# Layer 2 of a graph network: radial basis in place in two distance buffers, one chunk ahead

## The diff under test

The separate distance tile goes. Two tiles `rbf0` and `rbf1` take turns: distances land in one and are squared and exponentiated in place. SyncE loads the distances of chunks 0 and 1 ahead, and after that those of chunk c + 2 once all z blocks of chunk c are made; before, chunk c + 1 was loaded once Square of chunk c had read its distances. In its program ScalarE now computes the basis of chunk c + 1 ahead of the Silus of chunk c. Each Silu waits for its own w block of the chunk before rather than for all seven. The last turn is written out apart on ScalarE.

```diff
-            dist = ph.sb("dist", [51, JC * P])
-            rbf = ph.sb("rbf", [51, JC * P])
+            rbf = [ph.sb(f"rbf{z}", [51, JC * P]) for z in range(2)]
...
             if layer == 2:
-                load_dist(0)
+                load_dist(0, 0)
+                load_dist(1, 1)
...
-                    if layer == 2 and not (final and q == BUFS - 1):
-                        sp.wait_ge(dist_used, i * BUFS + q + 1)
+                    if layer == 2 and not (final and q >= BUFS - 2):
+
+                        sp.wait_ge(z_ready, i * TB + (q + 2) * NB)
                         sp.sem_inc(waited, 1)
-                        load_dist(i * BUFS + (q + 1))
+                        load_dist(q, i * BUFS + (q + 2))
...
-            with act.Fori(0, TURNS) as i:
+            def basis(i, q):
+
+                z, n = q % 2, i * BUFS + q
+                act.wait_ge(dist_in[z], i * (BUFS // 2 * 16) + (q // 2 + 1) * 16)
+                act.activation(rbf[z][:, :], rbf[z][:, :], ACT.Square, bias=k.rbf_bias[0:51, 0:1], scale=k.rbf_scale[0:51, 0:1]).then_inc(squared, 1)
+                act.wait_ge(squared, n + 1)
+                act.activation(rbf[z][:, :], rbf[z][:, :], ACT.Exp, scale=-50.0).then_inc(rbf_ready, 1)
...
                     if layer == 2:
-
-                        act.wait_ge(dist_in, n * 16 + 16)
-
-                        act.wait_ge(z_ready, n * NB + NB)
-                        act.activation(rbf[:, :], dist[:, :], ACT.Square, bias=k.rbf_bias[0:51, 0:1], scale=k.rbf_scale[0:51, 0:1]).then_inc(dist_used, 1)
-                        act.wait_ge(dist_used, n + 1)
-                        act.activation(rbf[:, :], rbf[:, :], ACT.Exp, scale=-50.0).then_inc(rbf_ready, 1)
-
-                        act.wait_ge(w_ready, n * NB + NB)
+                        if not (final and q == BUFS - 1):
+                            basis(i if q < BUFS - 1 else i + 1, (q + 1) % BUFS)
+
                         for b in range(NB):
+
+                            act.wait_ge(w_ready, n * NB + b + 1)
                             act.wait_ge(z_ready, n * NB + b + 1 + NB)
                             act.activation(u[:, b * 512:(b + 1) * 512], ring(zps, q * NB + b), ACT.Silu).then_inc(u_ready, 1)
+
+            if layer == 2:
+                basis(0, 0)
+            with act.Fori(0, TURNS - 1) as i:
+                turn(i, False)
+            turn(TURNS - 1, True)
```

More of the change, by code:

```diff
@@ L941, in edge_phase @@
             wps = ph.ps("wps", [P, 2048])
-            dist_in, dist_used = ph.sem("dist_in"), ph.sem("dist_used")
-            rbf_ready = ph.sem("rbf_ready")
+            dist_in = [ph.sem(f"dist_in{z}") for z in range(2)]
+            squared, rbf_ready = ph.sem("squared"), ph.sem("rbf_ready")
             z_ready, u_ready, w_ready, w_used = (ph.sem(x, credit=NB) for x in ("z_ready", "u_ready", "w_ready", "w_used"))
@@ L970, in load_chunk, with load_dist @@
                     sp.dma_start(eft[z][:, :], a["edge_attr_16_T"][:, bass.ds(c * (JC * P), JC * P)]).then_inc(attr_in[z], 16)
-            def load_dist(c):
-                sp.dma_start(dist[:, :], a["dist_T"][0:1, bass.ds(c * (JC * P), JC * P)].to_broadcast([51, JC * P])).then_inc(dist_in, 16)
+            def load_dist(q, c):
+                sp.dma_start(rbf[q % 2][:, :], a["dist_T"][0:1, bass.ds(c * (JC * P), JC * P)].to_broadcast([51, JC * P])).then_inc(dist_in[q % 2], 16)
             for q in range(BUFS):
@@ L1141, in _, with turn @@
         def _(act):
-            with act.Fori(0, TURNS) as i:
+            def basis(i, q):
[4 more added lines that the diff above has]
+                act.activation(rbf[z][:, :], rbf[z][:, :], ACT.Exp, scale=-50.0).then_inc(rbf_ready, 1)
+            def turn(i, final):
                 for q in range(BUFS):
@@ L1220, in z_block @@
                         def z_block(b):
-                            pe.matmul(ring(zps, q * NB + b), k.fw1[:, :], rbf[:, b * 512:(b + 1) * 512], start=True, stop=True).then_inc(z_ready, 1)
+                            pe.matmul(ring(zps, q * NB + b), k.fw1[:, :], rbf[q % 2][:, b * 512:(b + 1) * 512], start=True, stop=True).then_inc(z_ready, 1)
                         pe.wait_ge(rbf_ready, n + 1)
```

## The computation

```python
rbf = jnp.exp(-(distances[:, None] - centers) ** 2 / (2.0 * width * width))
cut = 0.5 * (jnp.cos(jnp.pi * distances / CUTOFF) + 1.0) * (distances <= CUTOFF)
W = (jax.nn.silu(rbf @ fw1 + fb1) @ fw2 + fb2) * cut[:, None]
messages = (h[src] @ pw + pb) * W
agg = jax.ops.segment_sum(messages, dst, num_segments=num_atoms)
return h + (jax.nn.silu(agg @ mw1 + mb1) @ mw2 + mb2)
```

## The kernel as it stood

| what | value |
|---|---|
| median time | 11363.92 us |
| profiled execution, span | 11371.2 us |
| layer 2 edge stage, first gather to the last copy of VectorE | 6536.44 to 8601.1 us |
| first and last of its 1568 gathers on GpSimd | 6536.44 and 8505.93 us |
| GpSimd from 6640 to 8500 us: idle for anything but its own issue | 0 us, each idle stretch at most 0.3 us |
| VectorE there, waiting for w blocks, 6700 to 8500 us | 720.2 us |
| ScalarE there, waiting for distances, 6700 to 8500 us | 479.8 us |
| granted TensorE clock there | 0.56 to 0.61 of full speed |

### Its profile

How to read it: one execution, slowest core, us unless ns; L and a number is a source line. 1 busy time by engine, 2 the same in 40 slices (tenths; PEclk the granted TensorE clock), 3 DMA queues, 4 the chain that set the end, 5 groups by cost and what they waited for, 6 DMA issues and landing times. The chain is left out here.

```text
span 11371.2 us, 101250 instructions
## 1 busy us (share of the span) xinstructions
PE 5469.1 (48%) x25095; PEld 4417.6 (39%) x25095; DVE 6116.0 (54%) x14809; ACT 2311.7 (20%) x3979; POOL 8105.1 (71%) x7075
## 2 busy tenths in 40 slices
PE   3025555555256555555552277777674333333320
PEld 2025555555245444444442244444343333333320
DVE  7837777777565445445442745455443344444446
ACT  2001111111133233233231133333332100000002
POOL 0577777777568888888888077777774577777774
PEclk7557777777555555555555555566656555555555
DMA  6735554555245555555554534344331233333332
GB/s 256 287 128 175 173 177 167 170 175 177 79 106 97 92 84 86 93 84 85 94 84 45 185 113 130 119 125 124 122 117 50 68 105 111 105 111 105 111 104 66
DMA packets 599284, 1388.89 MB, mean 122 GB/s; under 512 B 172180, under 2 KB 427414, under 8 KB 548358
## 3 DMA queue, kind: packets, MB, share of 16 engines
q0 software_dynamic: 401696, 474.45, 22.7%
q1 hardware_dynamic: 189198, 805.66, 20.3%
q10 hardware_dynamic: 8064, 105.98, 2.3%
HBM read 750.29 MB, written 635.28 MB: 122 GB/s over the span
## 5 line engine op out<-in xcount | busy, mean ns | idle before, releaser
L1027 POOL DMA_INDIRECT e_row<-tab,e_sidx x3136 | 3142.9, 1002 | 1233.9 <-issue 955.1
L1340 POOL DMA_INDIRECT by_src<-e_sums,e_to x1568 | 2498.7, 1594 | 531.7 <-issue 415.2
L1027 POOL DMA_INDIRECT e_row<-tab0s,e_sidx x1568 | 1674.9, 1068 | 479.1 <-issue 477.7
L1126 DVE SCALAR_TENSOR_TENSOR e_row<-e_row,e_kb 128x132 f32<-128x132 f32 (+1 forms) x4536 | 1617.7, 357 | 162.3
L1187 PE MATMUL e_eT<-ident,e_row 128*128 128x128 f32 x3136 | 712.0, 313 | 1394.0 <-DMA e_row<-tab0s,e_sidx 1394.0
L1213 PE MATMUL e_scp<-wet,e_eft 16*128 16x4 f32 x3136 | 677.5, 350 | 1448.0 <-DMA e_eft<-in_edge_attr_T 1448.0
L1471 PE MATMUL e_sps<-e_f,e_same 128*128 128x128 f32 x3136 | 764.9, 426 | 1141.7 <-issue 1094.0
L1213 PEld LDWEIGHTS e_scp<-wet,e_eft 16*128 16x128 f32 x3136 | 672.8, 328 | 1452.8 <-issue 748.1
L1471 PEld LDWEIGHTS e_sps<-e_f,e_same 128*128 128x128 f32 x3136 | 702.1, 329 | 1183.6 <-issue 1120.6
L880 DVE SCALAR_TENSOR_TENSOR e_f<-e_f,e_kb 128x132 f32<-128x132 f32 x3024 | 1079.2, 357 | 108.7
L1187 PEld LDWEIGHTS e_eT<-ident,e_row 128*128 128x128 f32 x3136 | 552.0, 221 | 1397.9 <-issue 1397.9
(11 more groups left out here) (279 smaller groups left out, 8007.2 us busy)
## 6 DMA issues: line engine op xcount, KB each, us to landing
rows<-e_row SPq DMA_DIRECT2D x112, 1904.0 KB
e_f<-spread SPq DMA_DIRECT2D x112, 1848.0 KB, 7.6
spread<-zero_rows ACTq DMA_DIRECT2D x56, 1848.0 KB
rows<-e_row SPq DMA_DIRECT2D x56, 1792.0 KB
e_attr<-in_edge_attr_T SPq DMA_DIRECT2D x56, 896.0 KB, 11.2
e_row<-tab,e_sidx POOLq DMA_INDIRECT x3136
by_src<-e_zero SPq DMA_DIRECT2D x98, 480.0 KB
n_part<-by_src SPq DMA_DIRECT2D x98, 448.0 KB, 5.9
```

Source lines behind the costliest of these rows:

```text
L1027: pool.indirect_dma_start(R[q][:, j, 0:GC], None, table, bass.IndirectOffsetOnAxis(ap=sidx[q][:, j:j + 1], axis=0)).then_inc(rows_in[q], 16)
L1126: ch.link(v.scalar_tensor_tensor(out=rq[:, j, 0:SUM], in0=prev, scalar=kb[q][:, j:j + 1], in1=rq[:, j, 0:SUM], op0=ALU.mult, op1=ALU.add))
L1340: pool.indirect_dma_start(k.by_src[j % SUMS], bass.IndirectOffsetOnAxis(ap=to[q][:, j:j + 1], axis=0), sums[q][:, j, :], None, compute_op= ...
```

## Forecast, written ahead of the run

The pace passes from GpSimd (35.2 us a chunk) to a 39.4 us loop; about 54 rounds from 6586 us, then 24 and 23 us, end near 8761 instead of 8601, 160 us slower: 11525 us, range 11410 to 11730.

## On the chip

The kernel now needs 1.7% more time.

The kernel after takes 11558.24 us (median of 4 runs, 11555.59 to 11560.52) against 11364.35 us before (4 runs, 11343.08 to 11370.38): ratio 1.0172, 95% interval 1.0157 to 1.0186. It is 194 us slower.

A forecast was written before the change was run, and what follows sets the result against it.

The forecast's parts named there:

- a loop that the change closed over every chunk: Layer 2's edge stage: load, landing, basis, Silus and last z blocks form one round of 39.4 us, above GpSimd's 35.2 us.
- GpSimd sets the pace before, and the gain can lie only behind the last gather: Layer 2's edge stage: gathers take 35.2 us a chunk; of 94 us behind the last gather, some 25 us would remain.
- The terms of the round: One round of layer 2's edge stage, from load to last z block: four terms with sum 39.4 us.
- 15.3 us from load to landing: Distance load in each round: takes 15.3 us, as the first load took without a store just ahead of it.
- 9.2 us to the end of Silu's table load: ScalarE in each round: from the landing of the distances to the end of Silu's table load, 9.2 us.
- 1.2 us of hand-overs: Each round, after the table load: a Silu and hand-overs, about 1.2 us.
- 13.7 us for three w and three z blocks at the low clock: TensorE at the end of each round: three w and three z blocks take 13.7 us at the low clock.
- The low clock stays: TensorE in the loop: keeps its low clock, since it idles some 8 us in each round.
- The stage was forecast to grow by 160 us: Layer 2's edge stage: ends near 8761 us instead of 8601, 160 us slower.

## Afterwards

### Why the prediction was right

The prediction was slower, 11525 us, with a range of 11410 to 11730; the kernel after took 11558 us.

**The main cause** is a loop that the change closed over every chunk. The distances of chunk c+2 are loaded only when the last z block of chunk c is made; ScalarE, which works in program order, waits for the distances of a chunk and makes its basis before it does the Silus of the chunk ahead; and the last z blocks of that chunk need those Silus, since the ring of PSUM banks for z holds four of a chunk's seven blocks. So a whole load stood in each round: 39.64 us measured over 53 rounds, above the 35.2 us that GpSimd's gathers for a chunk took before. The row buffers come free at the pace of the loop, so GpSimd waits for them; with four row buffers it could run ahead at first, so its first 18 chunks still kept 35.2 us each. What shows the loop to be the cause: with the basis moved behind the Silus, and nothing else changed, the kernel took 11308 us instead of 11558. With the order left alone and four buffers, so that each load starts two chunks earlier, it took 11305 us. Either cut of the loop takes all of the loss away. And one more ScalarE pass of 3.2 us in the basis made each round 3.35 us longer and the kernel 168 us slower, though ScalarE had 15 us of idle time in each round.

**GpSimd sets the pace before, and the gain can lie only behind the last gather.** This step held. In the stretch from 6640 to 8500 us GpSimd idled at most 0.3 us at a time. Both kernels with the loop cut have this pace back, and their stage is shorter than before by 73 and 70 us (2064.7 to 1992.0 and 1995.2), all of it behind the last gather: 23 and 24 us from its start to the end of the stage instead of 95. The prediction had put this at 70 us. The change as made could not collect it: GpSimd came to wait for row buffers, and 99 us followed the start of the last gather. As whole kernels the two gain only 48 and 51 us on the median before (11356 us): their stage starts 8 and 10 us later, and the execution of the kernel before that was profiled took 15 us more than this median.

**The terms of the round.** Forecast were 15.3 us from load to landing, 9.2 us to the end of Silu's table load, 1.2 us of hand-overs, 13.7 us for three w and three z blocks at the low clock, 39.4 us in all. One measured round had 16.0, 7.9, 1.0 and 13.7 us, the mean of all was 39.64 us. The choice of 15.3 us was the step with the most risk, as loads issued right behind a 1.8 MB store had taken 19 to 24 us, 21 in the median; in the new order the store had left some 16 us before the load (7533.69 and 7549.83 us), and from the third load on Square began 13.4 to 17.6 us after its load, 16.0 in the mean; so this term was 0.7 us too small, and the table load, hidden in 13 of 56 chunks, gave part of it back. The Trainium skill, page "DMA: Bandwidth & Descriptors", section "Rules for kernel authors", has it that a transfer is to be issued early and its semaphore waited on late, with compute between. The runs agree: with the load two chunks earlier the kernel took 11305 us instead of 11558. What they add is that "early" has to be measured from the wait that lets the load go: two buffers did not make it early.

**The low clock stays.** The forecast took the blocks in the loop at TensorE's low clock, as it would idle some 8 us in each round. The clock came out so: the three w and three z blocks took 13.7 us in every round, at the level of 1.2 GHz, and the granted clock from 7100 to 8100 us was 0.57 of full speed. The idle time was put too low: ahead of a chunk's first w block TensorE idled 12.4 us in the mean (571.4 us in 46 chunks). In 44 of 55 bursts it had reached 2.4 GHz by the z blocks at the end of its burst, which lie outside the loop and then took 3.70 us instead of 7.19, so it had longer to wait. The time of the round does not depend on this. In the trace of the kernel before, a z block and the w block behind it took 2.46 us together at 2.4 GHz and 4.55 at 1.2 GHz:

```profile
8526.11 1.12 PE L1222 MATMUL e_zps<-e_rbf,fw 51*128 51x512 f32 x2
...
8528.57 1.12 PE L1222 MATMUL e_zps<-e_rbf,fw 51*128 51x512 f32 x2
...
8569.88 2.07 PE L1222 MATMUL e_zps<-e_rbf,fw 51*128 51x512 f32 x2
...
8574.43 2.07 PE L1222 MATMUL e_zps<-e_rbf,fw 51*128 51x512 f32 x2
```

So three pairs would have been 6.3 us shorter, and the round about 33 us, below the gathers. That a TensorE at 2.4 GHz would have hidden the loop is an estimate worked out from these rows and was not run.

**What was mis-sized.** The stage was forecast to grow by 160 us and grew by 173. The first chunk's last z block ended 53 us after the first gather, not 50: the two loads issued together at the start landed after 17 and 31 us, where the first had taken 15.3 alone. Nearly all of the rest is the mean round, 0.2 us longer than forecast, 54 times. Outside of the stage 15 us came on top, 13 of them ahead of it. In six profiled kernels the stage began between 6536 and 6550 us, earliest in the kernel before; in the kernel after 4 us of this are there before the edge stage of layer 0 begins. Why is open.

**The block-by-block wait** got no term in the sum, and deserved none: with the whole-chunk wait put back the kernel took 11550 us, ratio 1.0171 against 1.0172. The Silus are released by the basis ahead of them, long after the w blocks.

### What to carry to other kernels

Before work is put "one chunk ahead" on an engine with a fixed program order, write down the loop that it closes: what releases the load, what waits for it, and what stands behind that wait. If the load's release depends on work that stands behind the wait for the load before it, the full latency of a transfer is in each round, as here with two buffers; put the speculative step behind the urgent one, or start the load by at least one more round. And where an engine off the critical path has a large idle share, that says nothing of its room inside such a loop: look at which wait ends last there.

### What the runs showed of the hardware

A distance load (714 KB into 51 partitions) took about 16 us beside the gathers in the kernel after, where the last store had been issued 15 to 21 us ahead of it. In the kernel before, the loads that Square waited for were issued about 1 us behind a 1792 KB store on the same engine's queue, and took 19 to 24 us beside the gathers, 21 in the median. The last load of the stage, issued after the last gather, took 13.4 us in the kernel after and 18.3 us in the kernel before. The two loads issued together at the start of the stage after landed after 17 and 31 us, nearly one after the other.

TensorE came to its full clock only late in a burst, and not in every one. Two rows of the kernel after:

```profile
7520.94 3.70 PE L1233 MATMUL e_zps<-e_rbf,fw 51*128 51x512 f32 x8
...
7559.66 7.19 PE L1233 MATMUL e_zps<-e_rbf,fw 51*128 51x512 f32 x8
```

A chunk's w blocks began at 7497.3 us, after 12.1 us of idle time, at 1.2 GHz; the z blocks at its end, from 7520.94 on, took 3.70 us for eight instructions, at 2.4 GHz. In the next chunk, begun at 7535.9 after 11.3 us of idle time, the same eight instructions from 7559.66 on took 7.19 us, still at 1.2 GHz. In neither was the part that lies in the loop at the high clock.

A switch between Square's or Exp's table and Silu's cost 1.28 us and nothing beside it that the trace shows: Exp ended at 7533.85, the table load ran from 7533.86 to 7535.14 and Silu began at 7535.16. The Trainium skill, page "ScalarE: Activation LUTs", section "What ACT_TABLE_LOAD costs", gives 1283 ns for the load and a drain of about 1380 ns more. The trace has the 1283 ns, in every one of the stage's 111 table loads, but no such drain around the load in the rows above, so 1.3 us is what a switch is worth here.
